# Radial inputs split inside the edge loop, edge sort placed between the attention folds, dense steps of 4, 4, 4, 4, 3, 3, 3 tiles

### Which function is being tuned?

```python
x = x + _L0_gnn_ref(_layernorm(x), edge_index, ...)      # attention, one gathered row per node
x = x + _L0_ffn_ref(_layernorm(x)[None], ...)[0]         # 8 experts, capacity 489
x = x + _L1_gnn_ref(_layernorm(x), edge_attr_20, ...)    # below
x = x + _L1_ffn_ref(_layernorm(x)[None], ...)[0]         # 8 experts, all applied, mixed by w

def _L1_gnn_ref(x, rbf, ..., ei):
    row, col = (ei[0], ei[1])
    filt = _silu(rbf @ Wf1 + bf1) @ Wf2 + bf2            # rbf: 53125 x 20
    msg = x[col] * filt
    agg = jax.ops.segment_sum(msg, row, num_segments=x.shape[0])
    ...

def _L1_ffn_ref(x, ...):
    h = relu(bn(einsum('bfd,edh->bfeh', x, W1) + b1))
    h = relu(bn(einsum('bfeh,ehk->bfek', h, W2) + b2))
    y = einsum('bfeh,ehd->bfed', h, Wo) + bo
    return einsum('bfed,fe->bfd', y, w)
```

### What does the change do?

The radial inputs are no longer read, split and stored at the start: each chunk of the edge loop loads the 20 input rows three times from the input itself into `att3`, ScalarE makes the rounded copy of all 84 rows (`inputs_high`), and VectorE subtracts it for the last 20 (`inputs_low`), two chunks ahead. In the loop `rows_low` now stands ahead of `window_message(c, b, 2)`. The counts of the edge sort no longer wait for the table store; 5 of 25 blocks are placed ahead of the first attention fold, 3, 2, 2, 2 between the folds and 11 after the expert slots; the sort's tiles lie over the buffers of `w2`, so ScalarE's rounding of `w2` waits for the slots to be stored. The dense stage has seven steps of 4, 4, 4, 4, 3, 3, 3 tiles instead of six of 4 and one of 1.

```diff
-STEPS = [(s, min(TOK, TILES - s)) for s in range(0, TILES, TOK)]
+N_STEPS = -(-TILES // TOK)
+STEPS = [(s * TOK - max(0, s - TILES % N_STEPS), TOK if s < TILES % N_STEPS else TOK - 1) for s in range(N_STEPS)]
...
-        S0 = 16784
+        S0 = 30112
...
+        att3 = [place(f"att3_{b}", W0 + b * WE, [KS, WE]) for b in range(2)]
...
-            rv = A["rbf_t"].rearrange("k (q e) -> (k q) e", e=RBF_ROW).rearrange("(p r) e -> p (r e)", p=HALF)
-            for lo, hi in RBF_PIECES:
-                sp.dma_start(rbf_full[:, lo:hi], rv[:, lo:hi]).then_inc(src_in, 16)
...
-            sp.wait_ge(rbf_stored, 2 * 16 * len(RBF_PIECES))
             sp.wait_ge(blk_counted, 1)
             expert_loads(0, False)
...
             def window_inputs(c, b):
                 if warm(c, 2):
-                    waits(sp, sp_passed, (hid_mm, (c - 1) * NT))
-                for q, half in enumerate((att_high_d, att_high_d, att_low_d)):
-                    sp.dma_start(att3s[b][q * STACK:q * STACK + N_RBF, :].bitcast(F32), half[:, bass.ds(c * WE, WE)]).then_inc(attr_in[b], 16)
+                    waits(sp, sp_passed, (att_low, c - 1))
+                for q in range(3):
+                    sp.dma_start(att3[b][q * STACK:q * STACK + N_RBF, :], A["rbf_t"][:, bass.ds(c * WE, WE)]).then_inc(attr_in[b], 16)
...
-            pool.wait_ge(src_in, 16 * (1 + n_rbf))
-            for lo, hi in RBF_PIECES:
-                made.inc(pool.tensor_copy(rbf_high[:, lo:hi], rbf_full[:, lo:hi]))
...
-                pool.dma_start(rbf_view(att_high_d)[:, lo:hi], rbf_high[:, lo:hi].bitcast(F32)).then_inc(rbf_stored, 16)
-                made.inc(pool.tensor_tensor(rbf_low[:, lo:hi], rbf_full[:, lo:hi], rbf_high[:, lo:hi].bitcast(F32), ALU.subtract))
...
-                pool.dma_start(rbf_view(att_low_d)[:, lo:hi], rbf_low[:, lo:hi].bitcast(F32)).then_inc(rbf_stored, 16)
-            pool.wait_ge(rbf_stored, 2 * 16 * n_rbf)
...
             act.wait_ge(w2_in, 16)
+            act.wait_ge(slots_stored, 16)
             act.activation(w2[0][:], w2_full[:], ACT.Copy).then_inc(w_high, 1)
...
+            def inputs_high(c, b, n):
+
+                act.wait_ge(attr_in[b], n * 48)
+                if warm(c, 2):
+                    act.wait_ge(hid_mm, (c - 1) * NT)
+                act.activation(att3s[b][:], att3[b][:], ACT.Copy).then_inc(att_high, 1)
...
-                    if left and t == 1:
+                    elif left and t == 1:
                         rows_high(c + 1, 1 - b, next_n(b, n))
+                        if left == 2:
+                            inputs_high(c + 2, b, n + 1)
...
             def count_blocks():
 
-                dve.wait_ge(src_in, 16 * (1 + len(RBF_PIECES)))
-                dve.wait_ge(tab_stored, 32 * FOLDS)
+                dve.wait_ge(src_in, 16)
...
             count_blocks()
+            place_blocks()
+            place_edges(0, 5)
+            placed = (5, 8, 10, 12, 14, 14)
             for f in range(FOLDS + 1):
+                if 1 <= f <= FOLDS and placed[f] > placed[f - 1]:
+                    place_edges(placed[f - 1], placed[f])
                 if f < FOLDS:
                     attend(f)
...
-            finish_counts()
+            place_edges(placed[FOLDS], TILES)
+            finish_slots()
...
+            def inputs_low(c, b):
+
+                low = slice(2 * STACK, KS)
+                dve.wait_ge(att_high, c + 1)
+                dve.tensor_tensor(att3s[b][low], att3[b][low], att3s[b][low].bitcast(F32), ALU.subtract).then_inc(att_low, 1)
...
                 if left:
                     one_hot(*nxt, next_n(b, n))
+                    rows_low(*nxt)
                 window_message(c, b, 2)
                 if left:
-                    rows_low(*nxt)
                     window_hidden_low(*nxt, 1)
+                if left == 2:
+                    inputs_low(c + 2, b)
                 window_message(c, b, 3)
```

More of the change, by code:

```diff
@@ L66 @@
 PADDED = W_TILES * HALF
-RBF_ROW = PADDED // HALF
 NT = 2
@@ L70 @@
 WIN = 64
-RBF_COLS = N_RBF * PADDED // HALF
-RBF_PIECES = [(v, v + RBF_COLS // 4) for v in range(0, RBF_COLS, RBF_COLS // 4)]
 PER_PART = 18
@@ L87 @@
 TOK = 4
-STEPS = [(s, min(TOK, TILES - s)) for s in range(0, TILES, TOK)]
+N_STEPS = -(-TILES // TOK)
+STEPS = [(s * TOK - max(0, s - TILES % N_STEPS), TOK if s < TILES % N_STEPS else TOK - 1) for s in range(N_STEPS)]
+FIRST_OF_STEP = {at: s for s, (at, n) in enumerate(STEPS)}
 CHAN = ["bf1", "bu1", "bu2", "gamma", "beta"]
@@ L134, in build @@
         msg_d = dram("msg_d", [MSG_ROWS, MSG_ROW])
-        att_high_d = dram("att_high_d", [N_RBF, PADDED])
-        att_low_d = dram("att_low_d", [N_RBF, PADDED])
         slot_d = nc.dram_tensor("slot_d", [HALF, W_TILES, 2], I32).ap()
@@ L237, in build @@
         src_w = place("src_w", 36400, [HALF, W_TILES], I32)
-        rbf_high = place("rbf_high", 19288, [HALF, RBF_COLS], F32R)
-        rbf_full = place("rbf_full", 27608, [HALF, RBF_COLS])
-        rbf_low = place("rbf_low", 27608, [HALF, RBF_COLS], F32R)
-        S0 = 16784
+        S0 = 30112
         row_f = place("row_f", S0, [HALF, W_TILES])
@@ L355, in build @@
         src_in = sem("src_in")
-        rbf_stored = sem("rbf_stored")
         blk_counted = sem("blk_counted")
+        blk_mm = sem("blk_mm")
         slots_sorted = sem("slots_sorted")
@@ L435, in build @@
         hot_ready, xw_high, xw_low, hid_low = same_ready, filt_ready, sum_mm, sum_copied
-        ends_copied = parts_added
+        att_high, att_low, ends_copied = edge_chain, agg_turned, parts_added
         block_landed, owner_ready, block_mm = [*part_in, agg_ready], sidx_ready, gidx_ready
@@ L626, in _ @@
             sp.dma_start(b2[:], A["b2"].partition_broadcast(HALF)).then_inc(b2_in, 16)
+            sp.wait_ge(slots_sorted, 1)
+            sp.dma_start(slot_d, slots[:]).then_inc(slots_stored, 16)
             sp.wait_ge(scattered, 16 * TILES)
@@ L629, in _ @@
                 expert_rows(b, b, False)
-            sp.wait_ge(slots_sorted, 1)
-            sp.dma_start(slot_d, slots[:]).then_inc(slots_stored, 16)
             expert_loads(1, True)
@@ L812, in low_weights @@
                 pool.tensor_tensor(w2[1][:], w2_full[:], w2[0][:].bitcast(F32), ALU.subtract).then_inc(w_low, 1)
-            def rbf_view(half):
-                return half.rearrange("k (q e) -> (k q) e", e=RBF_ROW).rearrange("(p r) e -> p (r e)", p=HALF)
-            n_rbf = len(RBF_PIECES)
-            pool.wait_ge(src_in, 16 * (1 + n_rbf))
-            for lo, hi in RBF_PIECES:
-                made.inc(pool.tensor_copy(rbf_high[:, lo:hi], rbf_full[:, lo:hi]))
-                pool.wait_ge(made.sem, made.n)
-                pool.dma_start(rbf_view(att_high_d)[:, lo:hi], rbf_high[:, lo:hi].bitcast(F32)).then_inc(rbf_stored, 16)
-                made.inc(pool.tensor_tensor(rbf_low[:, lo:hi], rbf_full[:, lo:hi], rbf_high[:, lo:hi].bitcast(F32), ALU.subtract))
-                pool.wait_ge(made.sem, made.n)
-                pool.dma_start(rbf_view(att_low_d)[:, lo:hi], rbf_low[:, lo:hi].bitcast(F32)).then_inc(rbf_stored, 16)
-            pool.wait_ge(rbf_stored, 2 * 16 * n_rbf)
             pool.wait_ge(idx_in, 32)
@@ L860, in _ @@
             for b in range(2):
-                pool.memset(att3s[b][:].bitcast(F32), 1.0).then_inc(edge_set, 1)
+                pool.memset(att3[b][:], 1.0).then_inc(edge_set, 1)
             pool.memset(w3[:], 0.0).then_inc(edge_set, 1)
@@ L974, in _ @@
             pe.matmul(bank[5][:, 0:TILES], upper[:], blk_tot[:], start=True, stop=True)
-            pe.matmul(bank[5][:, TILES:2 * TILES], ones[:], blk_tot[:], start=True, stop=True).then_inc(count_mm, 1)
+            pe.matmul(bank[5][:, TILES:2 * TILES], ones[:], blk_tot[:], start=True, stop=True).then_inc(blk_mm, 1)
             pe.wait_ge(small_w_in, 32)
@@ L1123, in gathers, with window_first @@
                         second_layer(f - 1)
-            def window_first(c, b, a, n):
+            def window_first(c, b, a):
                 if a == 0:
-                    pe.wait_ge(attr_in[b], n * 48)
+                    pe.wait_ge(att_low, c + 1)
                 if warm(c, 2):
@@ L1155, in window_chunk @@
                     if left and t % 2 == 0:
-                        window_first(c + 1, 1 - b, t // 2, next_n(b, n))
+                        window_first(c + 1, 1 - b, t // 2)
             def block_sum(j):
@@ L1179, in windows @@
                 for a in range(NT):
-                    window_first(0, 0, a, 1)
+                    window_first(0, 0, a)
                 chunks(pe, window_chunk, 1, W_CHUNKS)
@@ L1286, in bias_product @@
                     return
-                if t % TOK == 0:
-                    pe.wait_ge(mixT_ready, t // TOK + 1)
+                if t in FIRST_OF_STEP:
+                    pe.wait_ge(mixT_ready, FIRST_OF_STEP[t] + 1)
                 if t >= 1:
@@ L1480, in windows @@
             def windows():
+                for c in range(2):
+                    inputs_high(c, c, 1)
```

(39 more changed lines are left out.)

### What does the profiler show before the change?

The page is one execution under the profiler, slowest core; times in us unless marked ns, Lnnn a source line. Parts: engine busy times, 40 slices in busy tenths (PEclk is TensorE's granted clock), DMA queues, the critical chain, the costliest instruction groups (busy, mean ns, idle before and its releaser), DMA issues.

```text
span 1957.1 us, 33974 instructions
## 1 busy us (share of the span) xinstructions
PE 1493.5 (76%) x9179; PEld 1324.9 (68%) x9179; DVE 1162.6 (59%) x2494; ACT 917.4 (47%) x1779; POOL 729.3 (37%) x605
## 2 busy tenths in 40 slices
PE   4302338778407888888888849999949999999998
PEld 3202328668407888888887848888737788888887
DVE  5465888787655766677776753322174555555554
ACT  1102224444216777777777720111235556666665
POOL 0666354443325777777777750000020011111100
PEclk9655569888758999999999979999957989999999
DMA  6626156334135666666666657666210000000001
GB/s 174 231 47 181 47 164 209 103 120 155 46 120 169 197 196 189 198 200 193 197 198 192 199 192 287 246 248 247 78 50 1 1 17 17 17 17 16 1 0 66
DMA packets 113128, 255.60 MB, mean 131 GB/s; under 512 B 27426, under 2 KB 64028, under 8 KB 108188
## 3 DMA queue, kind: packets, MB, share of 16 engines
q1 hardware_dynamic: 83196, 182.23, 29.6%
q0 software_dynamic: 29856, 72.46, 10.3%
HBM read 158.03 MB, written 98.21 MB: 131 GB/s over the span
## 4 chain that ended last, share of the span: by engine, by line
PE 55%; DVE 20%; issue 9%; DMA 5%; ACT 4%; POOL 4%; SPq 2%; DVEq 1%; ACTq 0%; POOLq 0%
PE psum L549 35%; PE psum L1164 10%; DVE msgs L1933 5%; PE psum L1095 2%; DVE xws L1918 2%; DVE xn L1581 2%; ACT eh L1450 2%; POOL tdst L832 2%; POOL tsrc L833 2%; DVE ytmp L1806 1%; PE psum L1150 1%; DVE runs L1706 1%; PE psum L1149 1%; PE psum L964 1%; DVE stats L1570 1%
## 5 line engine op out<-in xcount | busy, mean ns | idle before, releaser
L916 POOL DMA_INDIRECT msg_d<-msgs x416 | 426.9, 1026 | 170.4 <-DVE msgs L1933 120.2
L549 PE MATMUL psum<-wf2s,eh 128*128 128x256 f32 x2496 | 377.4, 287 | 99.8 <-DVE xws L1918 99.6
L549 PEld LDWEIGHTS psum<-wf2s,eh 128*128 128x128 f32 x2496 | 328.2, 190 | 123.1 <-DVE msgs L1933 94.6
L2058 DVE TENSOR_TENSOR h<-h_full,h 128x500 fp32r<-128x500 f32 (+1 forms) x224 | 157.1, 705 | 186.3 <-ACT h L1549 186.2
L932 POOL CAST dw<-dw_full 128x1536 fp32r<-128x1536 f32 x8 | 12.4, 1552 | 654.5 <-PE psum L549 384.8
L1457 ACT ACTIVATE ends_x<-psum 128x256 f32<-128x256 f32 x416 | 160.8, 387 | 146.2 <-PE psum L1150 145.9
L1549 ACT ACTIVATE h_full<-psum,shf,scl 128x500 f32<-128x500 f32 (+1 forms) x224 | 162.4, 725 | 138.3 <-PE psum L549 136.5
L1164 PE MATMUL psum<-block_in,owner 128*125 128x256 f32 x900 | 199.8, 380 | 25.0 <-DVE owner L1956 25.0
L1933 DVE TENSOR_TENSOR msgs<-psum,ends_x 128x256 f32<-128x256 f32 x416 | 174.5, 420 | 48.0 <-ACT ends_x L1457 47.3
L1164 PEld LDWEIGHTS psum<-block_in,owner 128*125 128x125 f32 x900 | 167.7, 188 | 51.0 <-issue 25.2
L1923 DVE TENSOR_TENSOR eh<-eh_full,eh 128x512 fp32r<-128x512 f32 x208 | 144.0, 693 | 76.9 <-ACT eh L1450 58.0
(11 more groups left out here) (237 smaller groups left out, 2447.4 us busy)
## 6 DMA issues: line engine op xcount, KB each, us to landing
block_in<-msg_d SPq DMA_DIRECT2D x25, 2322.0 KB, 8.7
drow<-in_dst SPq DMA_DIRECT2D x104, 256.0 KB
w_full<-in_w SPq DMA_DIRECT2D x16, 1024.0 KB, 5.8
xw<-xn_d SPq DMA_DIRECT2D x208, 64.0 KB
msg_d<-zeros SPq DMA_DIRECT2D x25, 387.0 KB, 12.2
att3s<-att_high_d SPq DMA_DIRECT2D x208, 40.0 KB
msg_d<-msgs POOLq DMA_INDIRECT x416
rbf_full<-in_rbf_t SPq DMA_DIRECT2D x4, 1040.0 KB, 20.9
```

The lines of the kernel that those rows point to most:

```text
L549: ins = pe.matmul(dst, l[i], r[j], start=first and at == 0, stop=last and at == n - 1)
L916: pool.indirect_dma_start(msg_d, bass.IndirectOffsetOnAxis(ap=msgs[b][:, t, D + 1:MSG_ROW].bitcast(I32), axis=0), msgs[b][:, t, :], None, ...
L2058: dve.tensor_tensor(dst[1][:, o, 0:m], h_full[layer][o][:, 0:m], dst[0][:, o, 0:m].bitcast(F32), ALU.subtract).then_inc(low, 1)
```

### How fast was the old version?

| | |
|---|---|
| time before, median of 3 | 1949.41 us (1943.73 to 1951.17) |
| profiled execution, time / span | 1959.13 us / 1957.1 us |
| busy share of the span: PE, DVE, ACT, POOL | 76%, 59%, 47%, 37% |
| PE, DVE, POOL busy in 0 to 107 us | 38.26, 50.81, 33.89 us |
| PE, DVE, ACT, POOL busy in 592 to 1192 us (edge loop) | 497.07, 406.28, 408.57, 426.94 us |
| PE busy in 1440 to 1957 us (dense stage) | 494.29 us |

### Did it help?

New time over old: 1.0126, so slower.

The kernel became slower, though by less than the 2% from which a difference is counted: 1975.05 us against 1948.95 us (medians of 4 runs each), ratio 1.0126, 95% interval 1.0104 to 1.0148. The forecast was 1918 us. The profiled execution took 1977.06 us (span 1973.9 us) beside 1959.13 us (span 1957.1 us) before, so the two traces account for 17 of the 26 us.

The account below looks back on a forecast made before the run. Transfers were taken to bound the start, GpSimd the gathers, and GpSimd's 416 writes the edge loop (552 us). Sum: 1949.4 - 31 (start) - 1 (sort) + 3 (loop) - 2 (dense) = 1918 us, range 1898 to 1938.

Parts of the forecast that it names:

- The start: Kernel start: table store no longer queued behind radial traffic, gathers from about 76 us instead of 107.19; 31 us saved.
- the sort: Edge sort: counts and five blocks precede attention, the rest leaves the end of the gather stage; 1 us saved.
- The edge loop: Edge loop: GpSimd's 416 writes are the whole 552 us; added rounding and subtraction fill ScalarE's and VectorE's slack; 3 us charged.
- The strongest way to the other side: Edge loop: ScalarE and VectorE become the pace, 0.4 us more in 104 chunks, 42 us, about 1960 us; no own chance.
- The earlier `rows_low`: Edge loop: moved ahead, it feeds TensorE sooner but cannot beat GpSimd's writes; no saving of its own put on it.
- The dense steps: Dense stage: on a straight line seven steps cost the same either way; with floor saving and longer last step, -2 us.
- short products on a floor: Dense stage possibility: short products have a minimum cost, so a few microseconds are saved; longer last step gives about 2 back.

### Why was the prediction wrong?

The main cause, outright: the change made the kernel 26 us slower because the new subtraction of the edge inputs stands behind another instruction in VectorE's order, which closes a ring through three engines in the edge loop. TensorE's first products of a chunk (the first layer of the edge filter) need the subtraction. ScalarE's silu needs those products, and VectorE's low parts of the two hidden halves need the silu. Only behind the second of these does VectorE do the subtraction for the chunk after. The ring turns in 6.03 us, where a chunk had taken 5.28 us before at the pace of GpSimd's writes, and the loop grew from 549.4 to 615.5 us. With only the subtraction and the hidden half swapped the loop took 570.3 us, and with a message placed between the two as well it took 534.5 us and the kernel 1893.82 us, ratio to before 0.9702 (0.9669 to 0.9735), with no work removed. Swapping the two breaks the ring, which gives 45 us; the message between them gives another 36 us, because GpSimd's writes become shorter (1.086 to 0.996 us in the mean).

Point by point:

- **The start: right.** The forecast took 31 us for the table store that no longer waits behind the radial traffic, and 1 us for the sort. The first gather came 34.0 us earlier, 9.6 us behind the issue of the last small store where the forecast had about 10, and the stretch to the first expert product lost 1.9 us more. The sort between the attention folds cost nothing, since VectorE waited for gathers there (28.6 us before, 12.6 us after).
- **The edge loop: this step failed.** The forecast said that GpSimd's 416 writes are the whole loop, that the added rounding and subtraction would fill the slack of ScalarE and VectorE, and charged 3 us. Measured: +66 us. That the writes set the floor was right: with the order mended the loop is 534.5 us, and 416 x (0.996 + 0.30) = 539 us, the last four writes of which fall behind the loop's end. That the work fits into the slack was right too: it does so in that same run. What failed is the step from "the engines have idle time" to "the work fits where it was put". VectorE ran the subtraction in its place in the list, behind the waits of the instructions ahead of it. The subtraction itself waited for almost nothing (3.7 us of idle time in all), but the two hidden halves ahead of it in each chunk waited 137.4 us, nearly all for ScalarE's silu and most of it at the first half: 1.27 us against 0.17 us in the chunk looked at.
- **The strongest way to the other side: right in direction, wrong in kind.** It was told as ScalarE and VectorE becoming the loop's pace by their load, to about 1960 us. The amount of work alone isn't the cause: the same work in another order takes 81 us less in the loop.
- **The earlier `rows_low` (the low part of the gathered node rows): no gain, as the forecast said.** It called the move something that feeds TensorE sooner but cannot beat the writes. Put back into its old place alone, it left the time at 1973.2 us and the loop at 615.6 us.
- **The dense steps: mis-sized.** The forecast put -2 us, from a straight line through the busy time of 500- and 126-column products. In the traces the stage fell by 8 us against the same kernel with the old steps (527.4 to 519.0 us); the device times point the same way (1982.55 to 1975.05 us), with overlapping intervals. The straight line was the wrong shape, and what the forecast named as a possibility, short products on a floor, is what the rows show: 376 columns cost about their share of the 500-column price, 126 columns nearly twice theirs. In the timeline before, twelve products of 126 columns ran from 1786.46 to 1787.74 us, 0.107 us each, and twelve of 500 from 1751.96 to 1754.71 us, 0.229 us each; after, twelve of 376 ran from 1958.38 to 1960.42 us, 0.170 us each. Per layer and expert that is 12 x (6 x 0.229 + 0.107) = 17.8 us before and 12 x (4 x 0.229 + 3 x 0.170) = 17.1 us after, about 11 us over 16 of them (two layers, 8 experts), an estimate from these rows.

With the terms as measured in the traces, -34.0 - 1.9 + 0.8 + 66.1 - 1.1 - 13.2 gives the +17 us of the two spans; the other 9 us of the difference of the medians come mostly from the profiled execution before, which took 1959.13 us where its median is 1948.95 us.

### What carries over to other kernels?

When work is added to a loop of several engines, do not only add it up per engine: write down what stands ahead of it in its engine's order, what that waits for, and who waits for the new result; if the circle closes within one turn, its length is the new pace, however idle the engines are. Work that is due a turn later belongs ahead of whatever waits for this turn's results. When a loop runs at the pace of one engine's instruction, look also at what makes that instruction itself long, and at what is running when it starts.

### What did the runs show of the hardware?

The duration of GpSimd's indirect write depends on what VectorE is doing when the write starts. Three writes show it. The first is from the changed kernel with only the subtraction of the inputs moved ahead of the hidden half ("swapped only" below), the second from the changed kernel with only `rows_low` put back behind the message, the third from the changed kernel itself:

```profile
1007.07 0.69 DVE L1923 TENSOR_TENSOR eh<-eh_full,eh 128x512 fp32r<-128x512 f32 x1
1007.13 1.49 POOL L893 DMA_INDIRECT msg_d<-msgs  x1 [0.30 <-issue]
```
```profile
1006.13 0.68 DVE L1906 TENSOR_TENSOR att3s<-att,att3s 20x512 fp32r<-20x512 f32 x1
1006.29 1.38 POOL L893 DMA_INDIRECT msg_d<-msgs  x1 [0.30 <-issue]
1006.85 0.43 DVE L1933 TENSOR_TENSOR msgs<-psum,ends_x 128x256 f32<-128x256 f32 x1
```
```profile
1007.71 0.97 POOL L893 DMA_INDIRECT msg_d<-msgs  x1 [0.34 <-issue]
1007.74 0.69 DVE L1906 TENSOR_TENSOR att3s<-att,att3s 20x512 fp32r<-20x512 f32 x1
```

The first two writes start while a subtraction runs, and each ends 0.86 us after that subtraction's end. The third starts 0.03 us ahead of a subtraction and takes its usual 0.97 us. Sorted in this way (timelines, writes that start within 640 to 1100 us; a subtraction is `rows_low`, the subtraction of the inputs or the low part of a hidden half; "on 8 columns" is the swap with the inputs subtracted on 8 of 512 columns only, "message between" the swap with a message between the two):

```
                           start inside a subtraction,
                           0.2 us or more of it left      all others
run                        writes   mean us               writes   mean us
before                         44   1.19                     300   0.98
changed kernel                 43   1.12                     263   0.97
rows_low put back             171   1.24                     132   0.97
swapped only                   81   1.30                     205   0.97
swapped, on 8 columns          19   1.25                     310   0.97
swapped, message between        8   1.24                     341   0.97
```

All 366 writes of the left column end 0.84 to 0.87 us after the subtraction's end. Left out are 20 writes that start within the first 0.06 us of a subtraction, and 64 that start during the one-hot comparison, which reads a tile of SBUF and a column of another, and also drew some of them out (1.07 us in the mean). A message, which reads one tile from PSUM, drew out none. So it is not two subtractions back to back that make a write long, as was first assumed: in the changed kernel the hidden half and the subtraction stand back to back too, and only 43 of its writes start inside one. Nor was VectorE held up the other way round: hidden halves that start within 0.3 us behind a write's start take 0.68 to 0.72 us, subtractions of 512 columns 0.68 to 0.69 us.

The three kinds of subtraction read two tiles of SBUF. The Trainium skill, page "SBUF — State Buffer", section "Who interferes with whom", says that a VectorE instruction with two SBUF inputs contends with a GpSimd instruction that reads SBUF; the page's "Summary: rules for kernel authors" adds that the second one to issue waits until the first finishes. The 366 writes agree with that where the write comes second; where the subtraction comes second, its unchanged 0.68 us does not. What makes the write wait was not isolated by any run here. What was shown is that an order in which few writes start inside a subtraction gives the time back: 8 instead of 81 such writes, a mean of 0.996 instead of 1.086 us, a loop of 534.5 instead of 570.3 us.
